# Expert weights of a mixture-of-experts stage read as fp32 rows and cast by the gather, in place of a bf16 copy made in HBM beforehand

## The edit

The bf16 copy `wb` and its 16 casting transfers are left out, as is the wait for them. Each load of a slot reads the fp32 rows of `Wr` itself and casts them to bf16 on the way into `wsl`. The number of loads, their order and what they wait for are the same.

```diff
--- before.py
+++ after.py
@@ -75,7 +75,6 @@
     D["fbias"] = d("fbias", [1, 1024])
     D["out"] = d("out", [T, 1024], "ExternalOutput")
     D["xnd"] = d("xnd", [T, 1024], "Internal", BF16)
-    D["wb"] = d("wb", [NE * 128, 8192], "Internal", BF16)
     D["invd"] = d("invd", [NB * 128, 1], "Internal", I32)
     D["yd"] = d("yd", [NB * 128, 1024], "Internal", BF16)
     D["x1d"] = d("x1d", [T, 1024], "Internal", F32)
@@ -218,7 +217,7 @@
         p("wv_b", [128, 2, G, 256], BF16)
         p("ohl", [128, G, 512], BF16)
 
-    D.update(sems(nc, st, "fence iot vset prm prmp wq_in wff_in wcast brx_in bs_in b_lo ws_ok"))
+    D.update(sems(nc, st, "fence iot vset prm prmp wq_in wff_in brx_in bs_in b_lo ws_ok"))
     D.update(sems(nc, st, "v_mv a_sd v_nb a_xn p_tn a_tn p_g v_es a_es v_ml v_gm p_gt a_gt p_rk v_pos v_tok i_zero i_sc i_in v_rt"))
     D.update(sems(nc, st, "p_q a_q p_st a_sr v_dg p_bc v_qw p_f p_h a_sg v_z p_tk v_tk"))
     D.update(sems(nc, st, "p_y a_y p_tg v_tg wf_in v_ab p_ab v_te"))
@@ -271,11 +270,9 @@
             e.wait_ge(K.p_st, 1)
         else:
             e.wait_ge(K.p_tk, 4 * ch - 2)
-        e.dma_start(out=K.wb[tok(x), :].rearrange("p (a b) -> (p a) b", b=2048), in_=K.Wr[tok(x), :].rearrange("p (a b) -> (p a) b", b=2048)).then_inc(K.wcast, 16)
         for s in range(4 * x, 4 * x + 4):
             e.indirect_dma_start(out=K.invd[:, :], out_offset=bass.IndirectOffsetOnAxis(ap=K.posx[:, s % 2, s // 2:s // 2 + 1], axis=0),
                                  in_=K.toki[:, s // 2:s // 2 + 1], in_offset=None).then_inc(K.i_sc, 16)
-    e.wait_ge(K.wcast, 16 * NE)
 
 
 PRM = 16 * 4
@@ -720,7 +717,7 @@
     def weights(i):
         b = block_at(i)
         wait(e, K.p_y, i - NS + 1)
-        e.indirect_dma_start(out=K.wsl[:, i % NS, :], out_offset=None, in_=K.wb[:, :],
+        e.indirect_dma_start(out=K.wsl[:, i % NS, :], out_offset=None, in_=K.Wr[:, :],
                              in_offset=bass.IndirectOffsetOnAxis(ap=K.widx[:, b:b + 1], axis=0),
                              bounds_check=last, oob_is_err=False).then_inc(K.wl[i % NS], 16)
```

## What the kernel has to compute

```python
# layer 0, on xn = layernorm(x): attention with a fast-weight net, shared FFN, and 16 routed experts, top 2
s = softmax(raw_scores + expert_biases)            # xn @ centroids.T
topk_vals, topk_idx = jax.lax.top_k(s, 2)
g_topk = sum(one_hot(topk_idx, 16) * topk_vals[..., None], axis=-2)
xe = einsum('bsd,eod->bseo', u, Wr) + br           # Wr: 16 x 1024 x 1024, fp32
routed = einsum('bse,bseo->bso', g_topk, xe)
x = x + attention(xn) + (xn + routed + shared)
# layer 1: full attention with 16 heads, and one dense layer with ternary weights
```

## Where the time went without the edit

| what | value |
|---|---|
| time, median of 3 runs | 2550.1 us (2542.13 to 2553.86) |
| the profiled execution's own time | 2555.26 us |
| its span, slowest core (3) | 2553.5 us (cores: 2526.0 to 2553.5) |
| mean granted TensorE clock, cores | 0.965 to 0.974 |
| TensorE busy over the span | 2101.8 us, 82% |
| ScalarE busy | 1525.7 us, 60% |
| VectorE busy | 995.3 us, 39% |
| GpSimd busy | 445.5 us, 17% |
| queue of GpSimd's transfers (q0) | 127.03 MB, 25.4% of 16 engines' span |
| HBM read / written | 396.56 MB / 117.51 MB |
| chain that ended last | PE 68%, DMA 10% (wsl<-wb 4%), DVE 7% |

### Profiler output for the unedited kernel

How to read it: one execution, slowest core, us unless ns; L and a number is a source line. 1 busy time by engine, 2 the same in 40 slices (tenths; PEclk the granted TensorE clock), 3 DMA queues, 4 the chain that set the end, 5 groups by cost and what they waited for, 6 DMA issues and landing times.

```text
span 2553.5 us, 57768 instructions; the slowest of 8 cores (2526.0 to 2553.5 us)
## 1 busy us (share of the span) xinstructions
PE 2101.8 (82%) x20706; PEld 1288.8 (50%) x20706; DVE 995.3 (39%) x2285; ACT 1525.7 (60%) x1595; POOL 445.5 (17%) x446
## 2 busy tenths in 40 slices
PE   1227999999859999847788998888889999999988
PEld 0123444444324444423366666655656666666667
DVE  3335333334312311169863343333334434343423
ACT  2454333333102222247639999999999989988973
POOL 2431111111034444233200001010001001000000
PEclk9999999999979999979999999999999999999999
DMA  9766789888597676679841111121112122221235
GB/s 202 227 223 75 121 135 140 140 137 145 129 323 228 211 207 187 185 239 289 287 133 41 43 45 47 41 59 33 47 38 86 52 76 84 76 68 56 64 105 178
DMA packets 148732, 332.20 MB, mean 130 GB/s; under 512 B 25687, under 2 KB 74839, under 8 KB 144494
## 3 DMA queue, kind: packets, MB, share of 16 engines
q0 software_dynamic: 36224, 127.03, 25.4%
q1 hardware_dynamic: 100718, 180.51, 23.2%
q10 hardware_dynamic: 11520, 20.98, 2.2%
HBM read 396.56 MB, written 117.51 MB: 201 GB/s over the span
## 4 chain that ended last, share of the span: by engine, by line
PE 68%; DMA 10%; DVE 7%; issue 6%; ACT 6%; DVEq 3%; SPq 1%; POOL 0%; ACTq 0%; POOLq 0%
PE pbH L1175 10%; PE pbH L1220 10%; PE pbH L758 9%; PE pbH L1233 9%; PE pbH L1193 5%; PE pbH L1205 5%; DMA wsl<-wb,widx 4%; PE pbH L575 4%; PE pbH L615 4%; PE pbH L604 4%; DMA xt<-x 4%; ACT sexp L1286 3%; PE pbH L619 2%; DVE x1r L905 1%; DVE qw L697 1%
## 5 line engine op out<-in xcount | busy, mean ns | idle before, releaser
L1286 ACT ACTIVATE sexp<-pbH,ebs 128x1024 bf16<-128x1024 f32 x1024 | 1072.1, 1117 | 121.7 <-PE pbH L1220 97.8
L1233 PE MATMUL pbH<-va,sexp 128*128 128x65 bf16 x8192 | 343.4, 194 | 25.7 <-DVE att L1370 18.3
L1220 PE MATMUL pbH<-qx,kx 64*128 64x512 bf16 x2048 | 325.9, 386 | 35.6 <-ACT sexp L1286 34.0
L1233 PEld LDWEIGHTS pbH<-va,sexp 128*128 128x128 bf16 x8192 | 313.9, 98 | 62.3 <-issue 49.9
L758 PE MATMUL pbH<-wsl,xgT 128*128 128x512 bf16 x1280 | 305.8, 395 | 43.4 <-DMA wsl<-wb,widx 39.7
L1175 PE MATMUL pbH<-xn,wqk_b 128*128 128x256 bf16 x2048 | 266.9, 274 | 26.1 <-issue 19.7
L771 ACT CAST yb<-pbH 128x1024 bf16<-128x1024 f32 x80 | 81.0, 1013 | 336.1 <-PE pbH L758 336.1
L1175 PEld LDWEIGHTS pbH<-xn,wqk_b 128*128 128x128 bf16 x2048 | 182.2, 97 | 148.3 <-issue 128.6
L758 PEld LDWEIGHTS pbH<-wsl,xgT 128*128 128x128 bf16 x1280 | 125.5, 101 | 190.7 <-issue 67.5
L785 DVE COPY xgT<-pbH 128x1024 bf16<-128x1024 bf16 x80 | 55.3, 691 | 301.9 <-PE pbH L745 301.9
L890 PE MATMUL pbH<-tern,xn 128*128 128x512 bf16 x512 | 126.4, 404 | 28.3 <-DVE x1r L928 20.7
(11 more groups left out here) (200 smaller groups left out, 2555.1 us busy)
## 6 DMA issues: line engine op xcount, KB each, us to landing
xt<-x SPq DMA_DIRECT2D x64, 512.0 KB, 7.4
wb<-Wr POOLq DMA_DIRECT2D x16, 2048.0 KB, 22.4
yd<-yb ACTq DMA_DIRECT2D x80, 256.0 KB, 4.1
x1d<-xt SPq DMA_DIRECT2D x32, 512.0 KB, 19.9
x1p<-x1d SPq DMA_DIRECT2D x32, 512.0 KB, 7.2
x1f<-x1r SPq DMA_DIRECT2D x32, 512.0 KB, 5.9
xr<-x1f SPq DMA_DIRECT2D x64, 256.0 KB, 3.4
out<-xo SPq DMA_DIRECT2D x64, 256.0 KB, 2.2
```

The source lines that it names most:

```text
L1220: m = e.matmul(out=K.pb[2 * (t % 3) + half][:], lhsT=K.kx[rows, u % 2, lay, jb * 128:(jb + 1) * 128], rhs=K.qx[rows, u % 2, lay, c * TC:(c ...
L1233: m = e.matmul(out=K.pb[6][:, i * 66:i * 66 + 65], lhsT=K.sexp[:, t % 4, half * 512 + i * 128:half * 512 + (i + 1) * 128], rhs=K.va[:, (u ...
L1286: e.activation(out=K.sexp[:, t % 4, :], in_=K.pbH[t % 3][:, 0:1024], func=AF.Exp, bias=K.ebs[:, u % 2, 4 * h + c:4 * h + c + 1]).then_inc( ...
```

## Forecast, written ahead of the run

The prediction took TensorE to bound layer 0 and the chain through the loads to set the block stage's end. Plus 35 and 150 less 20 made plus 165, less 4 from layer 0, about plus 160: 2710 us, range 2635 to 2790.

## Timing with the edit

New time over old: 1.0494, so slower.

The changed kernel takes 2677.25 us (median of 4 runs; before 2548.57 us, median of 4 in the same comparison): a ratio of 1.0494, 95% interval 1.0451 to 1.0537, so about 126 us slower. Three of the medians in this document, this one (2674.56 us without it) and those with five slots and with even loads, include one disturbed execution each, which the ratios leave out. The profiled executions took 2555.26 us before and 2667.98 us after.

The account below looks back on a forecast made before the run.

Parts of the forecast that it names:

- layer 0 would give back 0 to 8 us: Layer 0 (200 to 690 us), bound by TensorE: removing the sixteen casts beside matmuls gives back little, 0 to 8 us.
- the added cost lies on the path: Block stage: the chain that sets the end goes through the slots' loads, issued only three steps, about 11.7 us, before use.
- The price of a load: Block stage: a load with the cast costs what casting the same 2.1 MB cost in layer 0, 18 us of all engines.
- The four loads at the start: Start of the block stage: four loads take some 72 us where they took 36, plus 35 us.
- The fifteen later loads: Block stage: 15 later loads come in clusters and stall about 10 us each on average: 150 us, less the 20 paid now.
- The sum: Whole kernel: plus 165 us in the block stage, less 4 from layer 0, about plus 160 us.

## Afterwards

### Why the change was slower, and the prediction's points

The change made the kernel 4.9% slower (2677.25 us against 2548.57; interval of the ratio 1.0451 to 1.0537) for one reason: each load of an expert's weights reads 4.2 MB of fp32 where it read 2.1 MB of bf16, in the stage in which TensorE waits for these loads, while the casts that it saves lay in a stage in which TensorE waits for none of them. With the casts kept and only the loads' source changed the kernel took 2676.91 us (ratio 1.0498, without the casts 1.0494), so the removal gave back nothing measurable. The expert stage grew from 368.7 to 489.0 us as a mean of the cores. On core 3 that is 97 us more of waits for weights (39.7 to 136.3) and 23 us more of matmuls at a lower granted clock (331.8 to 354.4 busy; clock 0.93 to 0.84).

It is the bytes read and not the cast. With two slots instead of four, the casting loads and loads that copy the whole fp32 rows without a cast made TensorE wait 196 and 195 us, and loads of the bf16 copy 104 us (means of the cores).

The waits come from how the loads are issued, in bursts and three steps ahead, as well as from one load's length. A fifth slot, with each load issued four steps ahead instead of three, shortened the stage by only 13 us and left the time at 2674.79 us. One load every five steps, some nine steps ahead, left 16.5 us of waits for weights on core 3 and took 2599.19 us. Spacing and lead changed together there, and what each is worth was not measured; the loads took 16.4 us or more to land, where three steps are 11.7 us, so with three steps of lead the spacing alone would have left waits. That run also makes two or three loads fewer and issues none that move nothing; how much of its 78 us is due to that was not tried. Its stage is still 46 us longer than before the change, with the DMA engines 88% busy and stores and gathers late. An even spread of bf16 loads was not run, so how much of that rest belongs to the fp32 bytes stays open.

Point by point:

- That layer 0 would give back 0 to 8 us, since TensorE bounds it: right, and at the low end. TensorE was busy for 54.4 of 60 us with the casts and without. The DMA share there fell from 0.88 to 0.22 and bought nothing: with the casts kept the time was the same within the noise.
- That the added cost lies on the path, as the chain went through the loads already: right. The same row of waits grew by 97 us on core 3.
- The price of a load, 18 us of all engines, taken from the casts in layer 0: this is the term that was mis-sized. On core 3 the first four steps, each held up by its own load, began 15.0 us apart (16.0, 14.8 and 14.1), where they began 8.8 us apart before. The casts in layer 0 wrote to HBM and ran beside the input's loads and stores; the casts of the stage write to the cores' SBUF. Both differences were there, and neither was measured by itself.
- The four loads at the start, forecast at 35 us more: the fourth step began 69.3 us after the first issue instead of 43.6, or 26 us more. Four loads at 15.0 us instead of 8.8 are 25 us. The forecast's two ends were also not counted from one point: its 72 us are the whole queue from the first issue, near the 69.3 measured, and its 36 us for before run from the fourth issue, 7.5 us later.
- The fifteen later loads, forecast at 150 us in place of 20: on core 3 their waits went from 19.5 to 93.3 us, 74 more, or 6.7 us a wait instead of about 10. A load that found the queue empty landed after 16.40 us and not after 20. About 20 us of the clock come on top, which the sum did not have. Two errors of opposite sign: too dear a load, and a missing term for the slower matmuls after a wait.
- The sum, 160 us, against 126 measured: right in direction and inside the range of 2635 to 2790 us, a quarter too large. The price of the load made it too large by more than that, and the missing term took part of it back.

Two notes from the Trainium skill stand beside this. Its page "DMA: Bandwidth & Descriptors", section "Specifications", puts the HBM limit of one core at about 358 GB/s. The first loads of 4.19 MB, 15.0 us apart, are an estimated 280 GB/s read, below that figure; these runs, all with eight cores loading at once, don't show what holds them there. The Trainium skill's page "TensorE: Matmul & The Clock Gate", section "What's actually happening", says that the array's clock falls to half after it has been idle and is given back when it is busy. The trace agrees: 0.55 in the step after a wait of 8.6 us, 1.00 behind it.

### What to carry to other kernels

A conversion made once, in a stage where the DMA engines are not on the path, can be worth keeping when the stage that reads the result waits for its loads, as here; adding up bytes or transfers over the whole kernel doesn't show that. Take the price of a load from its landings in a queue of its own kind, in the stage where it will run, and add the slower matmuls after each wait. Count how many loads are issued close together before buying lead: one more step of lead shortened the stage here by 13 us, and even spacing with nine steps of lead by 75 us.

### What the runs showed of the hardware that had not been expected

- A casting transfer from HBM to SBUF cost what a plain copy of its source cost: 47.5% of 574 us against 47.2% of 582 us of the queue, though the queue wrote 92.29 MB with the copy and 56.54 MB with the cast, gathers included.
- Doubling the bytes read made a queued load 1.7 times as long, 15.0 against 8.8 us. The first four loads shared the engines with a load of 4 MB for another stage, before and after, so part of both figures is that load's.
- Matmuls whose moving operand is every other bf16 element took 387 ns against 379 (medians).
